# A four-layer graph network: the first layer's softmax weight of each edge finished by scans ahead of the message loop

## The diff under test

The segments' stage now finishes the weight. A forward scan is followed by a backward one over the same row, which spreads each source's last value over its edges within a partition; what comes from the partitions before and behind is put in by one operation for each head and direction, masked to the partition's first and last run. The stage stores four weights for each edge. The message stage loads the fields in two parts, eight words from the record and four from the stored weights, in 16 pieces, not 8. The gathers, the table's columns for them, and the weight's operations with their Exp leave the message stage; the picked row is 129 words, not 141, and the lags go from 7 to 6.

```diff
-            for rep in range(2):
-                for k in range(HEADS):
-                    ch(e.tensor_tensor_scan(si[:, k, :], r["cont"][:, :], firsts[:, :, k],
-                                            0.0 if rep == 0 else r["carry"][:, k:k + 1], ALU.mult, ALU.add))
+            for k in range(HEADS):
+                ch(e.tensor_tensor_scan(si[:, k, :], cont, firsts[:, :, k], 0.0, ALU.mult, ALU.add))
...
+            for k in range(HEADS):
+                ch(e.tensor_tensor_scan(top[:, k, ::-1], back_mask, run[:, k, ::-1], NEG, ALU.add, ALU.max))
...
+            carry(ALU.add, ALU.max, NEG, True)
+            to_runs(top, r["head"][:, 1, :], r["tail"][:, 1, :], ALU.add, ALU.max)
             for k in range(HEADS):
-                ch(e.tensor_tensor(d0[:, k, :], d0[:, k, :], r["cont"][:, :], ALU.mult))
...
+                e.tensor_tensor(ex[:, k, :], al[:, k, :], top[:, k, :], ALU.subtract).then_inc(r["diffs"], 1)
             for k in range(HEADS):
-                ch(e.tensor_copy(both[:, :, k], r["m"][:, k, 1:T + 1]))
-                ins = e.tensor_copy(both[:, :, HEADS + k], r["al"][:, k, :])
...
+                e.wait_ge(r["exps"], k + 1)
+                ch(e.tensor_tensor_scan(run[:, k, :], cont, ex[:, k, :], 0.0, ALU.mult, ALU.add))
+            ch.wait()
+            for k in range(HEADS):
+                ch(e.tensor_tensor_scan(top[:, k, ::-1], back_mask, run[:, k, ::-1], 0.0, ALU.add, ALU.max))
...
+            carry(ALU.mult, ALU.add, 0.0, True)
+            to_runs(top, r["head"][:, 0, :], r["tail"][:, 0, :], ALU.mult, ALU.add)
+            ch(e.tensor_scalar(top, top, 1e-16, None, ALU.add))
+            ch.wait()
+            ch(e.reciprocal(top, top))
+            ch.wait()
+            e.tensor_tensor(sj.rearrange("p c k -> p k c"), ex, top, ALU.mult).then_inc(r["alpha_ok"], 1)
...
 def l0_messages(kn):
...
-            for c in range(8):
-                e.dma_start(fields[:, c * part:(c + 1) * part, :], rows[:, c * part:(c + 1) * part, CM:CM + META]
-                            ).then_inc(r[f"ld{c}"], 16)
-            ready = [(c + 1) * part // G for c in range(7)] + [STEPS]
-            for c in range(8):
-                e.wait_ge(r[f"ld{c}"], 16)
+            alphas = kn.run_al.rearrange("(t p) k -> p t k", p=P)
+            for c in range(LOADS):
+                at = slice(c * part, (c + 1) * part)
+                e.dma_start(fields[:, at, 0:META - HEADS], rows[:, at, CM:CM + META - HEADS]).then_inc(r[f"ld{c}"], 16)
+                e.dma_start(fields[:, at, META - HEADS:], alphas[:, at, :]).then_inc(r[f"ld{c}"], 16)
+            ready = [(c + 1) * part // G for c in range(LOADS - 1)] + [STEPS]
+            for c in range(LOADS):
+                e.wait_ge(r[f"ld{c}"], 32)
                 e.sem_inc(r["loaded"], ready[c] - (ready[c - 1] if c else 0))
...
-            def alpha_a(st):
-                wait_step(e, r["rows_ok"], st)
-                wait_step(e, r["msg_ok"], st, 4)
-                ch(e.tensor_tensor(r["a"][:, st.quad, :, :], few(r, st)[:, :, 0:HEADS],
-                                   r["meta"][:, st.ring, :, 8:8 + HEADS], ALU.add))
...
-                ch(e.tensor_tensor(a, a, few(r, st)[:, :, 2 * HEADS:3 * HEADS], ALU.mult))
...
-                ch(e.scalar_tensor_tensor(a, a, 0.2, a, ALU.mult, ALU.max))
...
                                    r["hs"][:, st.quad, :, 0:H].rearrange("p j (k c) -> p j k c", k=HEADS),
-                                   a.unsqueeze(3).to_broadcast([P, G, HEADS, H // HEADS]), ALU.mult))
+                                   meta[:, :, META - HEADS:].unsqueeze(3).to_broadcast([P, G, HEADS, H // HEADS]), ALU.mult))
...
-                e.tensor_tensor(a, a, few(r, st)[:, :, HEADS:2 * HEADS], ALU.subtract).then_inc(r["a_ok"], 1)
...
-            run_steps(e, ch, [(alpha_a, 6), (msg_a, 7), (local_a, 1), (alpha_b, 6), (msg_b, 7), (alpha_c, 6),
-                              (local_b, 1), (msg_c, 7), (table, 3)], STEPS, 0)
+            run_steps(e, ch, [(msg_a, 6), (local_a, 1), (msg_b, 6), (local_b, 1), (msg_c, 6)], STEPS, 0)
...
-            def exp(st):
-                wait_step(e, r["a_ok"], st)
-                e.activation(r["a"][:, st.quad, :, :], r["a"][:, st.quad, :, :], ACT.Exp).then_inc(r["exp_ok"], 1)
...
-            run_steps(e, ch, [(meta, 0), (exp, 5), (rows, 3), (copy, 1)], STEPS, 0)
+            run_steps(e, ch, [(meta, 0), (rows, 3), (copy, 1)], STEPS, 0)
...
-            for b in range(NB):
-                e.indirect_dma_start(r["ml"][:, b, :], None, kn.run_ml[:, :],
-                                     bass.IndirectOffsetOnAxis(ap=r["at"][:, b:b + 1], axis=0), bounds_check=EP - 1
-                                     ).then_inc(r["got"], 16)
```

More of the change, by code:

```diff
@@ L942, in l0_segments @@
 def l0_segments(kn):
-    kn.run_ml = dram(kn, "run_ml", (EP, 2 * HEADS))
+    kn.run_al = dram(kn, "run_al", (EP, HEADS))
     fl = flat(kn, kn.AC)
     firsts = fl.rearrange("p (c k) -> p c k", k=8)
-    d0 = fl[:, 0:HEADS * T].rearrange("p (k c) -> p k c", k=HEADS)
-    d1 = fl[:, HEADS * T:2 * HEADS * T].rearrange("p (k c) -> p k c", k=HEADS)
+    top = fl[:, 0:HEADS * T].rearrange("p (k c) -> p k c", k=HEADS)
+    ex = fl[:, HEADS * T:2 * HEADS * T].rearrange("p (k c) -> p k c", k=HEADS)
     hl = flat(kn, kn.Hn)
@@ L953, in l0_segments @@
     si = hl[:, HEADS * T:2 * HEADS * T].rearrange("p (k c) -> p k c", k=HEADS)
-    both = hl.rearrange("p (c k) -> p c k", k=2 * HEADS)
     piece = T // PIECES
     def build(r):
+        cont, mask, al, run = r["cont"][:, 0:T], r["mask"][:, 0:T], r["al"], r["run"]
+        back_cont, back_mask = r["cont"][:, T:0:-1], r["mask"][:, T:0:-1]
         turns = [0]
@@ L965, in sync, with carry @@
                             ).then_inc(r[f"ld{c}"], 16)
-            e.wait_ge(r["both_ok"], 1)
-            e.dma_start(kn.run_ml.rearrange("(p c) k -> p (c k)", p=P), hl).then_inc(r["st"], 16)
+            e.wait_ge(r["alpha_ok"], 1)
+            e.dma_start(kn.run_al.rearrange("(p c) k -> p (c k)", p=P), hl[:, 0:HEADS * T]).then_inc(r["st"], 16)
             e.wait_ge(r["st"], 16)
-        n_carry = 3
         def tensor(e, ch):
-            for i in range(n_carry):
+            for i in range(3):
                 e.wait_ge(r["ends_ok"], i + 1)
-                e.transpose(r["pa"][0:HEADS, 0:P], r["ends"][:, 0:HEADS], kn.ident[:, :])
-                e.transpose(r["pb"][0:HEADS, 0:P], r["ends"][:, HEADS:2 * HEADS], kn.ident[:, :]).then_inc(r["rows_ok"], 1)
+                for n, out in enumerate(("pa", "pb", "pd")[:2 if i == 0 else 3]):
+                    ins = e.transpose(r[out][0:HEADS, 0:P], r["ends"][:, n * HEADS:(n + 1) * HEADS], kn.ident[:, :])
+                ins.then_inc(r["rows_ok"], 1)
                 e.wait_ge(r["carried"], i + 1)
-                e.transpose(r["pc"][:, 0:HEADS], r["crow"][0:HEADS, 0:P], kn.ident[0:HEADS, 0:HEADS]
-                            ).then_inc(r["back"], 1)
+                for n, row in enumerate(("crow", "brow")[:1 if i == 0 else 2]):
+                    ins = e.transpose(r["pc"][:, n * HEADS:(n + 1) * HEADS], r[row][0:HEADS, 0:P], kn.ident[0:HEADS, 0:HEADS])
+                ins.then_inc(r["back"], 1)
         def vector(e, ch):
-            def carry(op0, op1, init):
+            def carry(op0, op1, init, backward):
                 i = turns[0]
@@ L990, in carry, with to_runs @@
                 ch(e.memset(r["crow"][0:HEADS, 0:1], init))
+                ch(e.memset(r["brow"][0:HEADS, P - 1:P], init))
                 ch.wait()
-                e.tensor_tensor_scan(r["crow"][0:HEADS, 1:P + 1], r["arow"][0:HEADS, :], r["pb"][0:HEADS, 0:P], init,
-                                     op0, op1).then_inc(r["carried"], 1)
+                ins = e.tensor_tensor_scan(r["crow"][0:HEADS, 1:P + 1], r["arow"][0:HEADS, :], r["pb"][0:HEADS, 0:P], init,
+                                           op0, op1)
+                if backward:
+                    ch(ins)
+                    ins = e.tensor_tensor_scan(r["brow"][0:HEADS, P - 2::-1], r["arow"][0:HEADS, P - 1:0:-1],
+                                               r["pd"][0:HEADS, P - 1:0:-1], init, op0, op1)
+                    ch(ins)
+                    ch.wait()
+                    ins = e.tensor_copy(r["ends"][:, 0:1], r["ends"][:, 0:1])
+                ins.then_inc(r["carried"], 1)
                 e.wait_ge(r["back"], i + 1)
-                ch(e.tensor_copy(r["carry"][:, :], r["pc"][:, 0:HEADS]))
+                n = 2 * HEADS if backward else HEADS
+                ch(e.tensor_copy(r["carry"][:, 0:n], r["pc"][:, 0:n]))
                 ch.wait()
+            def to_runs(values, front, back, op0, op1):
+                for n, there in enumerate((front, back)):
+                    for k in range(HEADS):
+                        ch(e.scalar_tensor_tensor(values[:, k, :], there, r["carry"][:, n * HEADS + k:n * HEADS + k + 1],
+                                                  values[:, k, :], op0, op1))
```

(127 more changed lines are left out.)

29 lines of the change are left out of this document (8 added, 21 removed).

## What the kernel has to compute

```python
xl = x @ W_lin + b_lin
s_i = xl @ W_att[:hc]
s_j = xl @ W_att[hc:]
alpha = s_i[row] + s_j[col] + b_att
alpha = jnp.where(alpha >= 0, alpha, 0.2 * alpha)
amax = jax.ops.segment_max(alpha, row, num_segments=n)
alpha = jnp.exp(alpha - amax[row])
asum = jax.ops.segment_sum(alpha, row, num_segments=n)
alpha = alpha / (asum[row] + 1e-16)
xh = xl.reshape(n, H, C)                      # H = 4 heads, C = 32
msg = alpha[:, :, None] * xh[row]
out = jax.ops.segment_sum(msg, col, num_segments=n)
```

## Baseline

| what | value |
|---|---|
| median of three runs | 8195.3 us |
| profiled execution, its own time | 8191.12 us |
| its span in the trace | 8189.3 us |
| VectorE's first operation of the segments' stage, its last | 1775.97 us, 1886.31 us |
| message stage's first instruction | 1897.0 us |
| first and last send of the message stage | 1981.3 us, 3230.2 us |
| busy from 2200 to 2400 us: PE, DVE, ACT, POOL | 80.6, 71.9, 57.8, 134.5 us |
| mean granted TensorE clock of the execution | 0.694 of full |

### One profiled run, no edit

How to read it: one execution, slowest core, us unless ns; L and a number is a source line. 1 busy time by engine, 2 the same in 40 slices (tenths; PEclk the granted TensorE clock), 3 DMA queues, 4 the chain that set the end, 5 groups by cost and what they waited for, 6 DMA issues and landing times. The chain is left out here.

```text
span 8189.3 us, 102438 instructions
## 1 busy us (share of the span) xinstructions
PE 4632.8 (57%) x25123; PEld 3529.8 (43%) x25123; DVE 4368.6 (53%) x14473; ACT 2621.6 (32%) x7316; POOL 4176.6 (51%) x4980
## 2 busy tenths in 40 slices
PE   8566667631443333653444445656565656777776
PEld 7454455421333332542333334344444444555555
DVE  7555555543333334773333335866666674555556
ACT  2233343311222223871000002833333333333333
POOL 0555555524666666445555553046666625555552
PEclk6666676655556656986666667877787776767768
DMA  1233333356111112632222221022222212222221
GB/s 54 81 105 101 104 106 105 101 62 55 46 46 44 47 45 67 163 77 62 59 58 60 58 58 35 3 61 66 66 68 66 67 32 60 56 54 55 56 56 44
DMA packets 834366, 533.67 MB, mean 65 GB/s; under 512 B 588597, under 2 KB 741001, under 8 KB 833417
## 3 DMA queue, kind: packets, MB, share of 16 engines
q1 hardware_dynamic: 702152, 261.57, 14.4%
q0 software_dynamic: 131648, 265.56, 11.0%
HBM read 399.11 MB, written 127.68 MB: 64 GB/s over the span
## 5 line engine op out<-in xcount | busy, mean ns | idle before, releaser
L1386 POOL DMA_INDIRECT l2e_rows<-l_rows,columns x832 | 797.1, 958 | 807.9 <-POOLq L226 363.0
L849 POOL DMA_INDIRECT src_records<-sort_rec,sort_idx x784 | 767.8, 979 | 693.7 <-DVEq L742 451.4
L1386 POOL DMA_INDIRECT spare<-l_rows,k_dst_of x784 | 741.0, 945 | 718.2 <-DVE l3e_prod L2431 300.9
L1386 POOL DMA_INDIRECT table<-l_rows,k_dst_of x784 | 740.1, 944 | 628.6 <-DVE l1e_prod L1624 342.9
L1252 POOL DMA_INDIRECT dst_rows<-l0d_out,l0d_idx x832 | 834.5, 1003 | 434.0 <-issue 239.0
L904 DVE TENSOR_TENSOR spare<-spare,l1e_pR 128x128 f32 x832 | 238.4, 287 | 863.5 <-DMA l0m_rows<-dst_rows 673.2
L1211 PE MATMUL l0d_pX<-table,l0d_ohT 128*128 x1664 | 391.0, 402 | 415.8 <-issue 202.3
L1594 PE MATMUL l1e_pG<-k_weights,table 64*128 64x128 f32 x1568 | 209.1, 408 | 721.5 <-ACT table L1615 649.7
L2364 PE MATMUL l3e_pH<-table,k_weights 50*128 50x256 f32 x784 | 349.3, 535 | 348.3 <-DMA const_lin<-src_lin 322.6
L1211 PEld LDWEIGHTS l0d_pX<-table,l0d_ohT 128*128 128x128 f32 x1664 | 333.6, 282 | 463.2 <-issue 463.2
L2264 PE MATMUL l2e_pR<-l2e_z,l2e_oh 128*128 128x128 f32 x1664 | 300.7, 337 | 373.4 <-DVE both L904 229.4
(11 more groups left out here) (414 smaller groups left out, 13387.4 us busy)
## 6 DMA issues: line engine op xcount, KB each, us to landing
l0m_rows<-dst_rows SPq DMA_DIRECT2D x196, 264.0 KB, 2.7
sort_rows<-lo_rows SPq DMA_DIRECT2D x196, 256.0 KB
sort_rec<-rec SPq DMA_DIRECT2D x98, 472.0 KB
l2e_lrow<-dst_local SPq DMA_DIRECT2D x208, 128.0 KB
table<-src_records SPq DMA_DIRECT2D x196, 128.0 KB
table<-src_records SPq DMA_DIRECT2D x196, 100.0 KB
dst_rows<-l0d_out,l0d_idx POOLq DMA_INDIRECT x832
l2e_rows<-l_rows,columns POOLq DMA_INDIRECT x832
```

Of the source, the lines that this page charges most:

```text
L849: e.indirect_dma_start(kn.by_src_rec[:, :], bass.IndirectOffsetOnAxis(ap=r["idx"][:, st.quad, j:j + 1], axis=0), r["rec"][:, st.quad, j, : ...
L1386: e.indirect_dma_start(r["rows"][:, i % ring, j, 0:width], None, table[:, :], bass.IndirectOffsetOnAxis(ap=columns[:, i * G + j:i * G + j ...
```

## Timing with the edit

Run time went up by 1.3%.

The changed kernel took 8310.4 us, the median of seven runs (8290.1 to 8319.0), beside 8199.3 us of the kernel before, the median of eight runs: a ratio of 1.0132, 95% interval 1.0110 to 1.0154. It is slower by about 110 us, where 8090 us and a gain had been forecast.

What follows compares the result with a forecast made beforehand. The prediction took GpSimd's own issue to bound the message loop once the Exp chain went; -165 + 59 - 5 + 2 = -109 us gave about 8088 us, forecast as 8090 us, 8045 to 8155 eight times in ten.

Steps and rivals of the forecast that it cites:

- a gain of 165 us: Message loop: removing the chain around the Exp leaves GpSimd's 834 + 239 = 1073 us and about 10 us of waits.
- Stages are closed by barriers, so a stage's saving is the kernel's.: Where the change acts, two stages run end to end, each closed by a barrier; what a stage saves, the kernel saves.
- The doubled packets cost 59 us, the gathers give 5.: Message stage's head: splitting every load doubles packets, 8 x 7.35 = 59 us more; 49 dropped gathers bring some 5 us.
- The segments' stage grows by 2 us.: Segments' stage: the tail behind the loads grows by about 6 us, the half-size store gives back 4 us.
- The prediction's own figures, 28 us in place of 31: Segments' tail: backward scans (2 x 7 us) and products or maxima (about 14) replace repeated scans (14) and some 17 us.
- With the chain around the Exp gone, GpSimd's own pace of 5.16 us a step sets the loop, 1073 us.: Message loop: other engines then need half or less of a step's 6 us, so GpSimd's issue sets 1073 us.
- The strongest way to slower: Loop held at 6 us a step by three other engines' ring, doubled packets stay: about 8250 us; over 0.5% slower 0.06.

## Afterwards

### Why the prediction was wrong

The kernel became 1.3% slower (8310 us beside 8199), about 110 us. By one profiled execution of each kernel, the message loop, from its first send to its last, takes 51 us more, the head of the message stage ahead of the first send 45 us more, and the segments' stage 20 us more. Two causes of like size stand behind the slow-down. The second load for each piece of the fields costs 55 us: without it the kernel took 0.7% less. And the loop lost where a gain of 165 us had been booked: GpSimd's waits within it went from 176 to 235 us. The main cause of the miss is the loop, 216 us off its term. (The forecast's terms add up to 8086 us, not the 8088 that is written; nothing hangs on that.)

*Stages are closed by barriers, so a stage's saving is the kernel's.* This held, and it worked against the change. The 57 us of longer issue reached the end: with the fields loaded as one load a piece, without the stored weights, the kernel took 0.7% less, 55 us.

*The doubled packets cost 59 us, the gathers give 5.* Right in kind, and near in size. The issue of the loads went from 61 to 118 us. Between its end and the first send there are now 12 us, not 23, so the gathers and the table's preparation had cost some 12 us. The head lost 45 us, and 54 had been forecast. The page "DMA: Bandwidth & Descriptors" of the Trainium skill (Why small descriptors are slow) names a fixed cost for each packet and descriptor; the trace agrees in that loads of 6,272 packets took about 4 us of issue at 32 bytes and at 16.

*The segments' stage grows by 2 us.* Here a size was wrong, and more exactly a term was missing. The parts that were priced cost what the rows of the old scans said: the eight backward scans took 13.7 us, an eight-operation merge took 7.7 us, and the store gave 3.7 us back. (The prediction's own figures, 28 us in place of 31, would even have made the tail 3 us shorter, where it wrote 6 us longer.) But the reciprocal of 3,136 columns was not priced. It took 19.75 us, 6.3 ns a column, eleven times the 1.80 us of the addition over the same data, and the final product with its strided output took 5.75 us. All of this lies between the last load and the store, where nothing hides it. The price could be read ahead: a reciprocal of 196 columns in the kernel before took 1.38 us, 7.0 ns a column. The page "VectorE: DVE Perf Modes" of the Trainium skill (First, the fixed hardware budget) says that the reciprocal is an iterated division with a repeat count of 8; the trace's factor of eleven goes the same way. Leaving the reciprocal out wasn't tried; its price is read from the trace.

*With the chain around the Exp gone, GpSimd's own pace of 5.16 us a step sets the loop, 1073 us.* This step failed, and with it the forecast. It took the 195 us of GpSimd's waits (of which 18.5 us lie ahead of the first send) to be the chain's price, because the last engine ahead of GpSimd was VectorE, and took GpSimd's back-to-back pace to be one that the other engines could feed. The runs say otherwise. A standstill is here a time of over 4 us in which TensorE, VectorE and ScalarE all do nothing.

- With the chain's four VectorE operations and the Exp put back, their result unused, the changed kernel's loop got shorter, from 1300 to 1265 us. So the chain was not the limit. How it shortens the loop isn't shown; GpSimd's pauses of over 2 us were then more and shorter, 50 with 185 us, where the changed kernel has 33 with 227 us.
- The loop alternates, with the chain and without it. In the changed kernel GpSimd sends five to seven steps without a break at 5.1 us each, the compute engines stand still for up to 14 us during them, and a pause of about 7 us follows when GpSimd has run dry. In the kernel before it was mostly four to six steps and a pause of about 4 us. The average is now 6.25 us a step; it had been 6.0.
- What is late is TensorE's work or the report of its end. ScalarE's copy of the picked rows started over 4 us after all it waits for, by the recorded ends, in 62 of 200 steps, and in 21 in the kernel before. VectorE and then GpSimd wait behind that copy.
- When GpSimd waited for its sends to land after each step, the standstills went from 53 to 5, no row copy was late, and a step took 7.04 us. So they go with GpSimd's unbroken sending, or with the pace and the bursts that it lets the others work in.
- TensorE's load isn't the whole reason. With the picks in bf16, TensorE's busy time fell by 40% and its granted clock stayed at 0.50, the loop fell to 1250 us, and 46 standstills remained, 284 us together where it was 445. Nor is it the lag: with VectorE's message operations one step later the loop stayed at 1306 us.
- Nor is it the loading of code: only 2 of the 53 standstills overlap a load of instructions.

The strongest way to slower had been named as a ring of the other three engines that keeps 6 us a step, with 8250 us. The pace was near that and the direction right, but that such a ring alone holds the loop isn't borne out: with the same program and work in these three engines, and GpSimd pausing in every step, and with it a slower pace, their standstills all but went.

What stays open is what holds up TensorE, or the report of its end. The page "SBUF — State Buffer" of the Trainium skill (Who interferes with whom) has VectorE and GpSimd share one pair of ports, which in some of VectorE's modes one of them holds for a whole instruction, and says of TensorE and ScalarE that they never wait on anyone. The trace doesn't fit an account by these ports. In the standstill from 2589.2 to 2601.1 us VectorE waited for ScalarE's copies and ScalarE for the picks, and the picks' completion on TensorE came at 2601.04 us for matmuls issued before 2588.5. Nor does a standstill end because the sends stop: 22 of the 53 ended while GpSimd was still sending. The draining run also keeps the compute engines from running ahead in bursts, so it doesn't tell the sends from the bursts. No run replaced the sends alone.

### What to carry to other kernels

A wait at the engine that sets the pace names who came last, not what would be saved without it. Before such waits are booked as gain, take out the wait ahead of the first instruction (129 of 364 us here), look at whether the rest is spread over the steps or comes in lumps, and follow a lump back to the engine that started later than everything it waits for: here ScalarE, behind TensorE. Price every new operation on the stretch between the last load and the store, the rare ones first, and count packets, not bytes, where a strided load is split in two.

### What the runs showed of the hardware

- Indirect sends in an unbroken row (1.27 us each, 25 to 37 us long in the changed kernel) came with standstills of TensorE, ScalarE and VectorE of up to 14 us; with 2.1 us of landing awaited every four sends these were gone but for the loop's last steps. Four sends a step were not kept at 5.1 us in any of the runs: the loop took 1229 us at best, 5.9 us a step.
- Matmuls issued by 2588.5 us reported their end at 2601.04 us, in a stretch in which GpSimd sent without a break. Why is open.
- Putting five small operations into every step of the changed kernel made its loop 34 us shorter.
- A reciprocal over 128x3136 float32 took 19.75 us on VectorE, 6.3 ns a column; an addition over the same data took 1.80 us.
- Loads of short strided runs were held back by packets: 6,272 packets took about 4 us of issue at 16, at 32 and at 48 bytes, and 12,544 of 48 bytes took 8.5 us.
